# VectorE takes a tile's transposed queries earlier in the last attention stage

**Profiler page.** The page is one execution under the profiler, slowest core; times in us unless marked ns, Lnnn a source line. Parts: engine busy times, 40 slices in busy tenths (PEclk is TensorE's granted clock), DMA queues, the critical chain, the costliest instruction groups (busy, mean ns, idle before and its releaser), DMA issues.

```text
span 1605.0 us, 28371 instructions
## 1 busy us (share of the span) xinstructions
PE 1503.3 (94%) x11312; PEld 757.2 (47%) x11312; DVE 1064.8 (66%) x1945; ACT 904.6 (56%) x1646; POOL 475.4 (30%) x360
## 2 busy tenths in 40 slices
PE   3699998988999999999999999999999999888699
PEld 1256664443444444444444444444444444454344
DVE  6689896676656776776667767776776666545323
ACT  5568774335876656565656565656565665433211
POOL 1188880002543322232223222322232221101000
PEclk9799999988999999999999999999999999998799
DMA  9645444832323433333333433333433346201032
GB/s 339 226 132 159 143 134 143 288 104 85 93 80 93 106 86 79 87 103 89 75 91 99 92 73 93 97 95 69 96 94 72 80 99 199 76 1 41 16 104 85
DMA packets 210652, 173.22 MB, mean 108 GB/s; under 512 B 145543, under 2 KB 154152, under 8 KB 208344
## 3 DMA queue, kind: packets, MB, share of 16 engines
q1 hardware_dynamic: 209224, 171.32, 38.2%
q10 hardware_dynamic: 1296, 0.09, 0.1%
HBM read 128.08 MB, written 9.73 MB: 86 GB/s over the span
## 4 chain that ended last, share of the span: by engine, by line
PE 79%; DVE 8%; DMA 4%; issue 3%; ACT 3%; POOL 2%; SPq 0%; POOLq 0%; ACTq 0%; DVEq 0%
PE bank L591 24%; PE bank L592 23%; PE bank L593 23%; PE bank L838 5%; DMA area<-in_ctx 3%; PE bank L651 1%; PE bank L823 1%; POOL area L2054 1%; POOL area L2037 1%; DVE area L1127 1%; DVE Ql L1199 1%; DVE area L1164 1%; DVE area L1167 1%; ACT area L1668 1%; DVE stats L1062 0%
## 5 line engine op out<-in xcount | busy, mean ns | idle before, releaser
L592 PE MATMUL bank<-area 128*128 128x512 f16 (+2 forms) x1664 | 483.1, 317 | 0.0
L591 PE MATMUL bank<-area 128*128 128x512 f16 (+2 forms) x1664 | 480.7, 318 | 1.5 <-DVE area L1191 1.1
L593 PE MATMUL bank<-area 128*128 128x512 f16 (+2 forms) x1664 | 481.5, 317 | 0.0
L2098 POOL TENSOR_TENSOR area<-area 128x512 f16<-128x512 f32 x128 | 148.9, 1163 | 297.0 <-ACT area L1840 297.0
L591 PEld LDWEIGHTS bank<-area 128*128 128x128 f16 (+1 forms) x1664 | 154.2, 97 | 146.0 <-issue 15.3
L593 PEld LDWEIGHTS bank<-area 128*128 128x128 f16 (+1 forms) x1664 | 154.4, 97 | 120.9
L592 PEld LDWEIGHTS bank<-area 128*128 128x128 f16 (+1 forms) x1664 | 154.4, 98 | 113.4
L1847 ACT ACTIVATE area<-bank 128x512 f16<-128x512 f32 x128 | 76.6, 598 | 220.8 <-PE bank L593 218.6
L1380 DVE SCALAR_TENSOR_TENSOR area<-bank,area 128x512 f16<-128x512 f32 x128 | 88.5, 692 | 152.8 <-ACT area L1841 152.7
L1383 DVE SCALAR_TENSOR_TENSOR area<-bank,area 128x512 f16<-128x512 f32 x128 | 88.2, 689 | 92.2 <-ACT area L1847 92.2
L1839 ACT ACTIVATE area<-bank 128x512 f16<-128x512 f32 x128 | 79.9, 624 | 91.6 <-PE bank L593 91.6
(11 more groups left out here) (228 smaller groups left out, 2781.4 us busy)
## 6 DMA issues: line engine op xcount, KB each, us to landing
area<-in_ctx SPq DMA_DIRECT2D x16, 1024.0 KB, 11.6
xn<-in_ctxT SPq DMA_DIRECT2D x16, 1024.0 KB, 4.8
area<-in_g_q SPq DMA_DIRECT2D x33, 256.0 KB, 2.8
g_pairs<-area SPq DMA_DIRECT2D x33, 256.0 KB, 2.1
Qh<-g_pairs SPq DMA_DIRECT2D x33, 256.0 KB, 2.7
area<-in_qw_q SPq DMA_DIRECT2D x32, 256.0 KB, 2.8
area<-in_scales_q SPq DMA_DIRECT2D x32, 256.0 KB, 3.9
area<-in_qw_o SPq DMA_DIRECT2D x32, 256.0 KB, 4.1
```

Source lines behind the costliest of these rows:

```text
L591: nc.tensor.matmul(ps, lh, rh, start=first, stop=False)
L592: nc.tensor.matmul(ps, lh, rl, start=False, stop=False)
L593: return nc.tensor.matmul(ps, ll, rh, start=False, stop=last)
L2098: pool.tensor_tensor(ksql[:, j, :], ksq[j % 2], ksqh[:, j, :], ALU.subtract).then_inc(s["q_sql"], 1)
```

**Timings so far.**

| | before |
|---|---|
| median of 3 runs | 1609.39 us (1607.05 to 1611.17) |
| the profiled execution's own time | 1606.75 us |
| its span | 1605.0 us |
| TensorE matmul busy | 1503.3 us (94%) |
| VectorE busy | 1064.8 us (66%) |
| ScalarE busy | 904.6 us (56%) |
| GpSimd busy | 475.4 us (30%) |
| mean granted TensorE clock | 0.967 |

**Task.**

```python
x = x + cross_attention(layernorm(x), ctx)        # ends in a projection 4096 -> 512
h = layernorm(x)
q, k, v = rope(h @ Wq), rope(h @ Wk), h @ Wv      # 32 query heads, 8 key/value heads
s = q @ k.T + causal
x = x + (softmax(s) @ v) @ Wo
h = layernorm(x)
x = x + ffn(h)
```

**Change tried.** In VectorE's program for the tail, `turned_low(6, t)` no longer stands behind `xattn_update(t + 1)`. For the first tile it is the first step of the loop; for the others it now closes the work on the former tile's keys, ahead of that tile's `attn_update` and `norm_out(5, ...)` and of the next `xattn_update`. No instruction is added or removed, and no other engine's program changes.

```diff
             keys_low(0)
             for t in range(TT):
+                if t == 0:
+                    turned_low(6, 0)
                 if t + 1 < TT:
                     xattn_update(t + 1)
-                turned_low(6, t)
-                if t + 1 < TT:
                     norm_out(ve, 4, t + 1)
                 soft_of(t)
...
                 turned_low(7, t)
                 if t + 1 < TT:
                     keys_low(t + 1)
+                    turned_low(6, t + 1)
                 attn_update(t)
                 norm_out(ve, 5, t)
             turned_low(8, TT - 1)
```

**Predicted.** The prediction took TensorE's waits for VectorE's low half of the queries to bound the tail. Freed waits of 2.1 + 2.5 + 1.8 + 3.7 = 10.1 us, less 1 us for pauses, gave 1600.3 us, range 1597.5 to 1604.0.

**After the run.** New time over old: 0.9909, so faster.

| | before | after |
|---|---|---|
| median of 6 runs | 1608.56 us (1606.54 to 1611.17) | 1593.68 us (1593.32 to 1599.35) |
| the profiled execution's own time | 1606.75 us | 1594.01 us |
| its span | 1605.0 us | 1592.2 us |
| first transposed tile of the tail to the feed-forward's first matmul | 135.36 us | 121.66 us |
| TensorE's granted clock in that stretch | 0.84 | 0.90 |

The kernel became faster by 0.9%: the ratio is 0.9909, 95% interval 0.9896 to 0.9922, or 14.6 us (12.5 to 16.7). Of the two profiled executions, the one of before was 1.8 us under its median, so the traces differ by 12.8 us of span only. The stretch of the tail differs by 13.7; ahead of it the execution after the change was 0.9 us later (1379.25 against 1378.31 us).

What follows compares the result with a forecast made beforehand.

Steps and rivals of the forecast that it cites:

- what bounds the stretch: Tail: TensorE stops ahead of each tile's scores for the queries' low half from VectorE, four waits, 11.3 us in all.
- the moved step fits: VectorE behind the key halves: the moved 0.69 us instruction fits into 0.98 us idle, hardly delaying the final update.
- the links that take over: What ends last per tile once the wait goes, leaving 2.1, 2.5, 1.8 and 3.7 us of gain.
- ScalarE's spreading of the values: First tile: it lasts until 1394.90 against TensorE free at 1394.53, so 2.1 of 2.5 us come free.
- VectorE's normalization: Third tile: it must end, at 1462.64, before the softmax that went at 1464.48, so 1.8 us come free.
- The fourth tile: Last tile's scores: the whole wait of 3.7 us comes free, with the softmax right behind.
- the size of a wait: TensorE's idle time ahead of the scores: one wait of 3.7 us and three of about 2.5 us.
- the sum: All four tiles of the tail: 2.1 + 2.5 + 1.8 + 3.7 = 10.1 us, nearly all on the chain setting the end.
- took off 1 us: Two of the scores pause 3.6 us with nothing to wait for; such pauses may grow, so the gain shrinks by 1 us.
- a way to the slow side: Clock stays lower after denser small matmuls: 60 more wide matmuls at 0.43 us cost 12.6 us, ending about 1612 us.

**Why the prediction was wrong.**

**The main cause of the gain.** Ahead of each tile's attention scores TensorE stood idle until VectorE had written the low float16 half of the transposed queries; the change takes these four waits off the path. With cuts at the same instructions they gave 11.3 us, 0.75 of which came back in the third tile. With them went time at the lower clock: 0.9 us behind the first tile's scores, 1.5 behind the second's. That makes 12.9 us. With 0.1 us of a shorter pause, 0.6 us in the third tile and 0.1 at the end it is the 13.7 us by which the tail's stretch shrank, 135.4 to 121.7 us. The 0.6 and the 0.1 at the end are less than these parts vary by when nothing in them is changed (16.8 to 18.0 and 25.1 to 25.9 us). The timed medians differ by 14.9 us. Undone for the last tile, that is with the first three moved alone, the kernel gained 8.2 us (5.8 to 10.6); with the last moved alone, 4.7 us (2.7 to 6.6).

**Right: what bounds the stretch, and that the moved step fits.** The prediction said that TensorE stops ahead of each tile's scores for a half that needs nothing from the updates ahead of it in VectorE's program, and that the moved instruction's 0.69 us fit into 0.98 us of VectorE's idle time. The waits of 11.3 us fell to 0.5, and VectorE still had 0.39 us idle before the final update, which started no later behind the key halves.

**Right: the links that take over.** In the first tile ScalarE's spreading of the values was to leave 0.4 us of the wait; 0.51 us stayed and 2.02 us came free, against the 2.1 forecast. In the third tile VectorE's normalization was to hold the softmax; it did, and gave back 0.75 us. The fourth tile was to give 3.7 us; moved alone it gave 3.90.

**Slightly off: the size of a wait.** The idle time before the scores was read as 2.5 and 3.7 us. From start to start they were 2.67 and 3.90, because the idle time is counted from the modelled end of the last wide matmul (0.38 us long), while the next one can start 0.22 us after its start. The Trainium skill (Perfetto Trace Analysis, Summary: the profiler window per engine type) calls TensorE's reported end an estimate. In all, the waits net of what took over gave 10.5 us where the sum had 10.1.

**The step that failed: the sum ended at the waits.** The prediction took off 1 us, for pauses within the scores that might grow when the wait ahead is gone. They did not: 3.6 us before, 3.4 after, and they sit at a fixed place of TensorE's program (22 more matmuls ahead of one made it come 22 earlier). And it put the clock at nothing in the sum and used it only as a way to the slow side, where 60 more slow matmuls would have given 1612.9 us with the 1 us taken off, not about 1612. The clock worked the other way: the trace of before has wide matmuls at 0.43 us from start to start behind each of the first two waits (1399.3 to 1401.0 and 1433.4 to 1435.1 us) and at 0.22 us right after; after the change there is none at 0.43 us up to the third tile's scores. The Trainium skill (TensorE: Matmul & The Clock Gate, Wait — 56ns, not 53.3ns?) gives 426.7 and 215.7 ns for 512 columns at the two levels, and this trace agrees with its 0.43 and 0.22 us. The missing terms are 1.1 for the pauses, 3.0 for the clock (with the 0.6 us in the third tile that no run ties to it), 0.4 for the waits' sizes and 0.1 at the end: 9.1 + 4.6 = 13.7 us.

**How much of the clock is shown to come from the waits.** Behind the first tile's scores it is shown: with TensorE kept busy by useless matmuls and every wait kept, the part took 6.1 us and not 7.0, just as when the wait was removed. For the 1.5 us behind the second tile's scores the cause is shown only as far as this. With the wait in place the clock fell 0.5 us behind the start of the scores; with the wait filled or removed that fall was gone. But a later fall, inside or behind the 1.6 to 2.5 us pause within these scores, took its place with the second tile moved alone and with the waits filled; it stayed away in all three kernels with the first two tiles moved. What decides about this later fall stays open. The Trainium skill (TensorE: Matmul & The Clock Gate, What's actually happening) says that the chip watches how busy TensorE has been, at a rhythm that does not start over with the kernel. An unchanged part took 10.2 us in one execution and 12.0 in another, which is what such a rhythm would do. But the gain in clock is not the luck of one execution: the mean granted clock over the whole launch was 0.962 to 0.969 in all 41 executions of the kernel before that were timed beside the experiments, 0.963 to 0.969 in ten with the second tile moved alone and 0.967 to 0.969 in six with the last alone, against 0.970 to 0.972 in four with the first two moved, 0.969 to 0.972 in four with the first three, and 0.971 to 0.974 in all six of the change.

**And the range.** The prediction started from 1609.4 us, the median of three runs; that of 21 later runs was 1608.3 (1609.2 and 1607.6 in two other sets). A start 1 us lower shifts the forecast towards the measured time, by 1 of the 6.6 us between 1600.3 and 1593.7.

**What to carry to other kernels.**

When one engine's in-order program makes a short, ready step wait behind a step that depends on a later event, hoisting it can be worth the whole wait on the other engine (here 10.5 of 11.3 us); check that the new place has idle time of its length and which link ends last then. If the waiting engine is TensorE, read the start-to-start spacing of its matmuls behind the wait: where they go at half speed, the wait can cost more than its idle time, here 0.9 us on top of 2.0 in the first tile. Such a gain in clock does not split by step here: the second tile's move alone took its wait away, but the clock fell there all the same. So add up waits per step, and clock only for the whole.

**What was not expected of the hardware.**

- The pause within the second tile's scores (1.6 to 2.5 us, "issue") stands at a fixed count of TensorE's instructions: 11 or 3 added matmuls per tile, 22 or 12 rows up to there, made it come exactly 22 or 12 rows earlier. The traces also show what goes with it. The DMA queue that the profile calls "instruction" moves 16 KB at a time, in 0.9 to 1.4 us each (before: 1429.83 to 1430.87 us, with the pause from 1430.14 to 1432.22). In the eight traces all 14 pauses of the tail's scores end 1.2 to 1.6 us after the end of such a transfer. The Trainium skill (Runtime: NRT & Kernel Launch, Instruction fetch mechanics) describes the program as fetched block by block and the cost of a block's end as mostly hidden. The trace agrees on the blocks; about 2 us of the cost were not hidden within these runs of small matmuls. That TensorE stood still for lack of instructions is inferred from the times, and no run changed the transfers alone.
- The last tile's pause (1.5 to 1.9 us) was absent in both kernels with filled waits. There the added matmuls had moved the transfer out of the scores. The kernel before has one within them (1488.59 to 1492.00 us, first line); with 11 and 16 matmuls added there is no packet at all (1487.60 to 1489.82 us, second line):

```profile
q8 instruction: 1, 0.02, 1.8%
```

```profile
DMA packets 0, 0.00 MB, mean 0 GB/s; under 512 B 0, under 2 KB 0, under 8 KB 0
```

- Removing 2.7 us of waiting from the second tile alone brought the kernel only about 2.1 us (0 to 4.2), and the stretch in the trace only 1.3: the part behind these scores took 1.55 us longer than before, at a clock of 0.71. How much of this is the removed wait's doing is not shown, since the same part took 1.8 us longer in another kernel that left it unchanged.
